# Softmax attention over 1,024 keys: two heads' score products in one round, value products in halves of a group

**Profiler page.** How to read it: one execution, slowest core, us unless ns; L and a number is a source line. 1 busy time by engine, 2 the same in 40 slices (tenths; PEclk the granted TensorE clock), 3 DMA queues, 4 the chain that set the end, 5 groups by cost and what they waited for, 6 DMA issues and landing times. The chain is left out here.

```text
span 1776.0 us, 31598 instructions; the slowest of 8 cores (1761.2 to 1776.0 us)
## 1 busy us (share of the span) xinstructions
PE 1516.0 (85%) x12514; PEld 867.3 (49%) x12514; DVE 1056.2 (59%) x1568; ACT 791.4 (45%) x1391; POOL 235.6 (13%) x218
## 2 busy tenths in 40 slices
PE   7999899489999999997687878779788787788785
PEld 3444499445555555554332632643463363265364
DVE  4824566355666566665757637727655764775664
ACT  4324455145655556554333324324344343444343
POOL 0002012300000000000104204202201211310310
PEclk9989999689999999999778989889899899899888
DMA  7001154120000000004013104102201301310300
GB/s 226 1 21 42 27 170 125 29 62 12 11 18 13 17 11 7 13 1 121 0 24 84 38 22 98 38 13 69 62 14 42 89 2 32 74 38 26 82 19 16
DMA packets 44382, 80.28 MB, mean 45 GB/s; under 512 B 9216, under 2 KB 28432, under 8 KB 42832
## 3 DMA queue, kind: packets, MB, share of 16 engines
q1 hardware_dynamic: 41872, 69.96, 14.4%
q0 software_dynamic: 2368, 8.29, 1.7%
HBM read 48.34 MB, written 5.24 MB: 30 GB/s over the span
## 5 line engine op out<-in xcount | busy, mean ns | idle before, releaser
L1667 DVE TENSOR_REDUCE l2a_top<-banks 128x1 f32<-128x1024 f32 x128 | 156.7, 1225 | 160.7 <-PE banks L1593 148.3
L1603 PEld LDWEIGHTS banks<-ident,l2a_p 128*128 128x128 f32 x1024 | 109.7, 141 | 100.0 <-ACT l2a_p L1723 69.7
L1723 ACT ACTIVATE l2a_p<-banks,l2a_top 128x1024 f32<-128x1024 f32 x128 | 142.7, 1115 | 15.4 <-DVE l2a_top L1667 4.5
L1593 PE MATMUL banks<-l2a_k,l2a_q 64*128 64x512 f32 x512 | 145.9, 648 | 2.0 <-PEq L1525 2.0
L1714 ACT COPY l2a_pt<-banks 128x512 f32<-128x512 f32 x128 | 75.0, 586 | 161.8 <-PE banks L1603 161.8
L1603 PE MATMUL banks<-ident,l2a_p 128*128 128x128 f32 x1024 | 139.9, 280 | 2.5 <-ACT l2a_p L1723 2.5
L1617 PE MATMUL banks<-l2a_pt,l2a_v 128*64 128x256 f32 x1024 | 137.4, 390 | 0.0
L2583 PE MATMUL banks<-l3f_sh,l3f_wq 128*128 128x512 f32 (+4 forms) x192 | 95.8, 583 | 25.9 <-issue 16.7
L2572 PE MATMUL banks<-l3f_sq,l3f_heads 128*16 128x512 f32 (+4 forms) x192 | 85.7, 530 | 9.5 <-ACT l3f_sq L2553 9.5
L1676 DVE COPY l2a_pt<-banks 128x512 f32<-128x512 f32 x128 | 87.1, 680 | 3.4 <-PE banks L1603 3.4
L1617 PEld LDWEIGHTS banks<-l2a_pt,l2a_v 128*64 128x64 f32 x1024 | 63.6, 136 | 51.9 <-issue 25.3
(11 more groups left out here) (431 smaller groups left out, 2909.5 us busy)
## 6 DMA issues: line engine op xcount, KB each, us to landing
l3f_rot<-l3f_straight SPq DMA_DIRECT2D x64, 128.0 KB, 2.3
l3f_wq<-in_l3f_wqk SPq DMA_DIRECT2D x7, 1024.0 KB, 5.8
moe_ew<-in_moe_experts SPq DMA_DIRECT2D x16, 386.0 KB, 5.6
l3f_rot<-l3f_straight SPq DMA_DIRECT2D x48, 104.0 KB, 2.2
l3f_rot<-l3f_straight SPq DMA_DIRECT2D x48, 96.0 KB, 2.2
l2a_q<-l2a_q SPq DMA_DIRECT2D x32, 128.0 KB, 2.3
l3f_wv<-in_l3f_wv SPq DMA_DIRECT2D x7, 512.0 KB, 6.1
l3f_wo<-in_l3f_wo SPq DMA_DIRECT2D x7, 512.0 KB, 3.7
```

The lines of the kernel that those rows point to most:

```text
L1593: ins = pe.matmul(k.bank[:, 2 * (u % 2) + c, :], b.q[r, h ^ c, P * qi:P * qi + P], b.k[r, h, :], start=True, stop=True)
L1603: ins = pe.transpose(k.bank[:, 4 + half, P * c:P * c + P], p[:, u % 2, at:at + P], k.ident[:, :])
L1667: dve.tensor_reduce(top[:, u % 4:u % 4 + 1], two(2 * (u % 2)), AX.X, ALU.max, negate=True).then_inc(S["top"], 1)
L1723: act.activation(p[:, u % 2, :], two(2 * (u % 2)), ACT.Exp, bias=top[:, u % 4:u % 4 + 1], accum_out=total[:, m % 2, i:i + 1]).then_inc(S[" ...
```

**Old kernel.**

| what | before |
|---|---|
| time, median of 3 runs | 1780.79 us |
| span of the profiled execution (its slowest core) | 1776.0 us |
| TensorE matmul busy, whole span | 1516.0 us (85%) |
| VectorE, ScalarE, GpSimd busy, whole span | 1056.2, 791.4, 235.6 us |
| stage of the change | 375.7 to about 816 us |

**Computes.**

```python
Q = (X @ Wq).reshape(n, s, NUM_HEADS, KEY_WIDTH)
K = (X @ Wk).reshape(n, s, NUM_HEADS, KEY_WIDTH)
V = (X @ Wv).reshape(n, s, NUM_HEADS, VALUE_WIDTH)
inv_sqrt_d = 1.0 / math.sqrt(KEY_WIDTH)
raw_attn = jnp.einsum('bshe,bthe->bsth', Q, K * inv_sqrt_d)
attn = jax.nn.softmax(raw_attn, axis=2)
A = jnp.einsum('bsth,bthe->bshe', attn, V).reshape(n, s, NUM_HEADS * VALUE_WIDTH)
...
xq = fp4_quant_dequant(x)
```

**Patch.** Units are paired into 64 rounds, each of both heads on the same 128 queries. TensorE's order in a round is: the scores of both units, half of the value products of the group before, turn of the first unit, a projection task, turn of the second unit, and in every second round the turning of the shares. Values are projected in four tasks of two tiles instead of two of four, so that each round but those of the last pair has a task. VectorE takes both maxima, then a quantisation step, an inversion or a division, then both copies; ScalarE takes both exponentials, then the copies. The two ScalarE operations of the quantiser (sign and size) go to two rounds. Counts that the semaphores wait for follow the new order of tasks.

```diff
-    AHEAD = 2
-    plan = {0: ("queries", 0), 2: ("queries", 1), 4: ("keys", 0), 6: ("keys", 1), 8: ("values", 0), 10: ("values", 1)}
+    ROUNDS, EACH = U // 2, PER // 2
+    SLICE = ROUNDS // ffn.SLICES
+    plan = (("queries", 0), ("queries", 1), ("keys", 0), ("keys", 1), *(("values", n) for n in range(4)))
...
+    made, shared, order = {}, {}, 0
+    for v in range(ROUNDS):
+        e, n = divmod(v, EACH)
+        if e + 1 < PAIRS:
+            made[v], order = order, order + 1
+        if v >= 2 and v % 2 == 0:
+            shared[v // 2 - 1], order = order, order + 1
+    shared[GROUPS - 1] = order
...
-                    share_of = KT // GROUP
-                    for u in range(AHEAD):
-                        scores(u)
-                    for u in range(U):
-                        turn(u)
-                        if u in tasks:
-                            make(u)
-                        if u >= GROUP:
-                            weigh(u // GROUP - 1, range(share_of * (u % GROUP), share_of * (u % GROUP) + share_of))
-                        if u + AHEAD < U:
-                            scores(u + AHEAD)
+                    for v in range(ROUNDS):
+                        scores(2 * v)
+                        scores(2 * v + 1)
+                        if v >= 2:
+                            weigh(v // 2 - 1, range(KT // 2 * (v % 2), KT // 2 * (v % 2) + KT // 2))
+                        turn(2 * v)
+                        if v in made:
+                            make(v)
+                        turn(2 * v + 1)
+                        if v >= 2 and v % 2 == 0:
+                            shares(v // 2 - 1)
...
-                    for u in range(U):
-                        greatest(u)
-                        if u:
-                            keep_turned(u - 1)
-                        if u % GROUP == 0 and u:
-                            invert(u // GROUP - 1)
-                        if u % GROUP == 0 and u >= 2 * GROUP:
-                            divide(u // GROUP - 2)
-                        if u in QUANTISE:
-                            g, n = QUANTISE[u]
+                    for v in range(ROUNDS):
+                        greatest(2 * v)
+                        greatest(2 * v + 1)
+                        if v % 2 == 0 and v:
+                            invert(v // 2 - 1)
+                        if v in QUANTISE:
+                            g, n = QUANTISE[v]
                             ffn.qz.vector_step(dve, own, n, g, ffn.slice(g))
-                    keep_turned(U - 1)
+                        if v % 2 and v >= 3:
+                            divide(v // 2 - 1)
+                        keep_turned(2 * v)
+                        keep_turned(2 * v + 1)
...
-                    for u in range(U):
-                        if u:
-                            keep_turned(u - 1)
-                        exponent(u)
-                        if u - 1 in tasks:
-                            keep(u - 1)
-                        if u in SIGN:
-                            ffn.qz.scalar_sign(act, SIGN[u], ffn.slice(SIGN[u]))
+                    for v in range(ROUNDS):
+                        exponent(2 * v)
+                        exponent(2 * v + 1)
+                        if v in SIGN:
+                            g, n = SIGN[v]
+                            (ffn.qz.scalar_sign, ffn.qz.scalar_size)[n](act, g, ffn.slice(g))
+                        keep_turned(2 * v)
+                        if v in made:
+                            keep(v)
+                        keep_turned(2 * v + 1)
+                        if v >= 2 and v % 2 == 0:
+                            keep_shares(v // 2 - 1)
```

More of the change, by code:

```diff
@@ L1404, in scalar_sign, with scalar_size @@
         act.activation(b["sign"][:, 0:F], b["a"][:, 0:F], ACT.Sign).then_inc(self.S["signed"], 1)
+    def scalar_size(self, act, j, x):
+        b, nb, blocks, wide = self.views(j, x)
+        F = x.shape[1]
+        act.wait_ge(self.S["a"], j + 1)
         act.activation(b["t"][:, 0:F], b["a"][:, 0:F], ACT.Abs).then_inc(self.S["signed"], 1)
@@ L1457, in wide_attention @@
     GROUPS = U // GROUP
-    AHEAD = 2
     HALVES = 2
-    QUANTISE = {PAIRS * PER // ffn.SLICES * g + 4 * n + 6: (g, n) for g in range(ffn.SLICES) for n in (*Quantiser.SCALE, *Quantiser.ROUND)}
-    SIGN = {PAIRS * PER // ffn.SLICES * g + 4 * Quantiser.SCALE[-1] + 8: g for g in range(ffn.SLICES)}
-    plan = {0: ("queries", 0), 2: ("queries", 1), 4: ("keys", 0), 6: ("keys", 1), 8: ("values", 0), 10: ("values", 1)}
+    ROUNDS, EACH = U // 2, PER // 2
+    SLICE = ROUNDS // ffn.SLICES
+    QUANTISE = {SLICE * g + 2 * n + (2 if n in Quantiser.SCALE else 4): (g, n) for g in range(ffn.SLICES) for n in (*Quantiser.SCALE, *Quantiser.ROUND)}
+    SIGN = {SLICE * g + 2 * Quantiser.SCALE[-1] + 3 + n: (g, n) for g in range(ffn.SLICES) for n in range(2)}
+    plan = (("queries", 0), ("queries", 1), ("keys", 0), ("keys", 1), *(("values", n) for n in range(4)))
     def unit(u):
@@ L1467, in unit, with made_until @@
         return e, n // GROUP * GQ + n % GROUP // 2, n % 2
-    tasks = {}
-    for u in range(U):
[L1471 to L1479, removed]
+    made, shared, order = {}, {}, 0
[6 more added lines that the diff above has]
+    shared[GROUPS - 1] = order
+    def made_until(e, kind, of):
+        return made[EACH * e + plan.index((kind, of))] + 1
     with ExitStack() as ctx:
@@ L1504, in project_keys, with project_values @@
                 return ins
-            def project_values(pe, b, half, bank):
-                for i in range(4):
-                    at = P * (4 * half + i)
+            def project_values(pe, b, first, count, bank):
+                for i in range(count):
+                    at = P * (first + i)
                     ins = pe.matmul(k.bank[:, bank, P * i:P * i + P], k.xn[:, at:at + P], b.wt[:, 2, :], start=True, stop=True)
@@ L1516, in keep_keys, with keep_values @@
                 return act.copy(b.k[:, h, :], k.bank[:, bank, :])
-            def keep_values(act, b, half, bank):
-                return act.copy(b.v[:, 4 * half:4 * half + 4, :].rearrange("p a b -> p (a b)"), k.bank[:, bank, :])
+            def keep_values(act, b, first, count, bank):
+                return act.copy(b.v[:, first:first + count, :].rearrange("p a b -> p (a b)"), k.bank[:, bank, 0:P * count])
             def swap(sp, b, half, done):
@@ L1547, in _ @@
                     for half in range(HALVES):
-                        project_values(pe, bufs[0], half, 4 + half).then_inc(S["v"], 1)
+                        project_values(pe, bufs[0], 4 * half, 4, 4 + half).then_inc(S["v"], 1)
                     ffn.by_token(pe, 6)
@@ L1572, in _ @@
                         for half in range(HALVES):
-                            sp.wait_ge(S["kept"], tasks_until(e, 2 * half))
+                            sp.wait_ge(S["kept"], made_until(e, "queries", half))
                             swap(sp, bufs[b], half, S[f"swapped_{b}"])
                         if e + 3 < PAIRS:
-                            sp.wait_ge(S["made"], tasks_until(e, 10))
+                            sp.wait_ge(S["made"], made_until(e, "values", 3))
                             given.load_pair(sp, slice(e + 3, e + 4), b, S[f"loaded_{b}"])
@@ L1588, in scores @@
                         if e and u == PER * e:
-                            pe.wait_ge(S["kept"], tasks_until(e - 1, 6))
+                            pe.wait_ge(S["kept"], made_until(e - 1, "keys", 1))
                             pe.wait_ge(S[f"swapped_{e % 2}"], 32 * HALVES * (e // 2 + 1))
@@ L1611, in weigh @@
                             if m * GROUP % PER == 0 and m:
-                                pe.wait_ge(S["kept"], tasks_until(m * GROUP // PER - 1, 10))
+                                pe.wait_ge(S["kept"], made_until(m * GROUP // PER - 1, "values", 3))
                             if m:
@@ L1622, in shares @@
                     def shares(m):
+                        pe.wait_ge(S["kept"], shared[m])
                         pe.wait_ge(S["spread"], m + 1)
@@ L1625, in shares, with make @@
                             ins = pe.transpose(k.bank[:, 7, P * i:P * i + P], wide[:, m % 2, 2 * i:2 * i + 2, :].rearrange("p a b -> p (a b)"), k.ident[:, :])
[L1626 to L1630, removed]
+                        ins.then_inc(S["made"], 1)
+                    def make(v):
+                        e = v // EACH + 1
+                        kind, of = plan[v % EACH]
                         b = bufs[e % 2]
[L1632 to L1636, removed]
+                        if made[v]:
+                            pe.wait_ge(S["kept"], made[v])
+                        if kind == "queries":
                             if e >= 3 and of == 0:
@@ L1642, in make @@
                         else:
-                            ins = project_values(pe, b, of, 7)
+                            ins = project_values(pe, b, 2 * of, 2, 7)
```

(67 more changed lines are left out.)

**Forecast.** The prediction took TensorE to bound the stage, with savings only in passages between whole-array and part-array matmuls. From 1781 us it took 32 us saved and added 10 us lost, giving 1759 us, range 1742 to 1785.

**Effect.** Change in run time: -0.47%.

The median after the change is 1772.79 us (1770.19 to 1817.46 us, 14 runs) against 1780.78 us before (14 runs of the same series): a ratio of 0.9953, 95% interval 0.9939 to 0.9968. The kernel is faster by 0.5%: the medians differ by 8.0 us, and the ratio means 8.4 us. Chips of these runs gave one die a lower granted clock in many executions; such runs are left out of the ratio.

What follows compares the result with a forecast made beforehand.

Steps and rivals of the forecast that it cites:

- TensorE bounds the stage: In the stage's windows TensorE is always busy at full clock, VectorE and ScalarE under two thirds; no matmul is removed.
- A passage between whole-array and part-array work: TensorE switching between whole-array and half-array matmuls costs 0.17 to 0.19 us; about 2.8 saved per round, 32 us over 64.
- The first turn fits narrowly: A round's first turn needs 1.22 + 1.12 us and some 0.2 us hand-over; scores and values cover about 2.8 us.
- The second turn waits for ScalarE's copy: ScalarE copies the first turned half behind its second exponential: no wait after long tasks, 0.15 us after values, 0.7 us without task.
- the 10 us: Total loss counted against the saving: second-turn waits together with start, end and the quantiser's steps.
- forecast 22 us: Net kernel gain forecast: 32 us saved on passages, 10 us lost, taking 1781 to 1759 us.
- The chances: Whole kernel: faster by over 1% 0.53, within 1% 0.34, slower by over 1% 0.13.
- The strongest way to slower: Merging passages saves nothing and both turns wait 0.3 us each round for exponential and copy: 1800 us or so.

**Why the prediction was right in its direction and wrong in its size.**

The main cause of the outcome: the new order saved nearly the passages that were forecast, some 30 us, but new waits ahead of the second turn of a round gave back 17 us and the ends of the stage 2.6. The stage, from the first score matmul to the last value product, went from 444.2 to 434.3 us. Turning each unit into its own banks, which takes most of those waits away, brought it to 421.1 us.

- **TensorE bounds the stage, and the gain must come from between its matmuls.** Right. The matmuls are the same, and the stage became 9.9 us shorter.
- **A passage between whole-array and part-array work costs 0.17 to 0.19 us, 2.8 of them are saved in a round, 32 us in all.** Right in mechanism and in the price of one; the count was slightly high. A round saves three passages, but keys projected between the two turns put two back, in two rounds of eight, so it is 2.5 in a round with tasks and 3 without. Eight rounds in the middle of the stage went from 55.65 to 53.26 us, and 4 x 0.31 us of that are waits behind values tasks: 3.6 us saved by 20 passages, 0.18 us each. Seven such stretches give 25.4 us. Four units without task went from 12.61 to 12.99 us with two waits of 0.74 us, so 1.1 us were saved, 4.4 us in the last pair of heads: 29.8 us together. With two passages more in each unit of the old kernel its stage grew from 444.2 to 481.2 us, 0.15 us for each.
- **The first turn fits narrowly.** Right. In a round that had no value products to do, the first turn began 3.69 us after the scores; with them it begins after 3.79 us. So the exponential is there 0.1 us early.
- **The second turn waits for ScalarE's copy: nothing behind a long task, 0.15 us behind a values task, 0.7 us in rounds without task.** This is the term that was mis-sized. Behind a values task it was 0.31 us, 28 times, 8.7 us instead of 4.2. Without a task it was 0.74 us, 5.9 us instead of 5.6. The cause was half right: the prediction saw ScalarE's second exponential as what holds the copy back. When VectorE made that copy, with no exponential ahead of it, the turns moved only from 1.57 to 1.50 us apart. Allowing for VectorE's slower copy (0.69 us against 0.57), the exponential adds some 0.19 us to each wait, an estimate from those rows. The rest is the round trip through the bank that both turns share: half a turn, the copy and its signal.
- **Quantiser steps, start and end are in the 10 us.** They weren't: the waits above took those 10 us alone. In the four rounds in which ScalarE has a sign or size operation, that operation stands ahead of the copy, and the rounds took 7.37 and 7.59 us instead of 6.55 and 7.07: 2.7 us. The saved 29.8 us less 8.7, 5.9 and 2.7 leave 12.5 us, and 9.9 were measured. The other 2.6 us lie at the start and the end of the stage. Of them 1.0 us is in the last 32 value products: on five of eight cores these ran at a granted clock of 0.5, in 5.2 to 5.4 us instead of 3.7. The rest is not split.

So of the forecast 22 us the stage lost 2 to the count of the passages and 10 to waits and ends. The chances leaned to a gain of over 1% because these were put at 10 us and not at 20; the outcome lay within 1%. The strongest way to slower that was named had passages that cost nothing and waits of 0.3 us in both turns of each round. The first turn did not wait; the second waited 0.3 us for the copy, in 28 of 64 rounds; and the passages did cost. Its sum was off as well, if each of the two turns waits 0.3 us: in 64 rounds that is 38 us, which gives 1819 us and not 1800.

**What to carry to other kernels.**

Group TensorE's work by whether it uses the whole array or parts of it. Each change of kind cost 0.15 to 0.20 us here, whatever the dependencies.

When work is grouped so, the same buffer is reused at once: two turns through one pair of banks stand a full round trip apart (fill half, copy, signal: 1.5 us with VectorE's copy, 1.57 us with ScalarE's behind an exponential), and whatever doesn't fill it is idle. Price that round trip before the change, for each kind of filler, or give the second its own banks: scores that have been read are free to be written.

A filler that is shorter than the wait costs nothing, so a task taken out of it saves nothing.

**What the runs showed that I had not expected.**

GpSimd's copy that spreads the shares got slower for a reason outside its own work: it always took 0.40 us before, and up to 1.36 us after.

That instruction in the kernel before (count, then ns minimum, median, maximum):

```profile
L1762 POOL COPY l2a_wide<-l2a_sum x32: 395/400/402, 390.9 to 815.5; 128x256 f32<-128x256 f32 x32
```

And in the kernel after:

```profile
L1769 POOL COPY l2a_wide<-l2a_sum x32: 393/1080/1361, 395.6 to 806.9; 128x256 f32<-128x256 f32 x32
```

No copy took the median: it lies between two kinds. Of the 32 copies 12 took 0.40 us, four 0.80 us and 16 1.36 us.

In the new order the copy is released just ahead of a quantiser step on VectorE. Two of these, timeline of the kernel after:

```profile
463.93 0.69 DVE L1387 TENSOR_SCALAR fp_z_a<-fp_z_t 128x1072 f32<-128x1072 f32 x1
...
464.07 0.80 POOL L1769 COPY l2a_wide<-l2a_sum 128x256 f32<-128x256 f32 x1 [14.04 <-DVE l2a_sum L1687]
```

```profile
503.26 1.25 DVE L1391 SCALAR_TENSOR_TENSOR fp_z_q<-fp_z_t,fp_z_q 128x1072 f32<-128x1072 f32 x1
...
503.41 1.36 POOL L1769 COPY l2a_wide<-l2a_sum 128x256 f32<-128x256 f32 x1 [11.99 <-DVE l2a_sum L1687]
```

All 16 copies of 1.36 us stand beside a step with two inputs, the four of 0.80 us beside a step with one (L1387, L1389), and all 20 end 0.26 us behind that step. Beside the other step with one input, a maximum (609.79 to 611.03), the copy took 0.40 us from 609.93. The page "SBUF — State Buffer" of the Trainium skill, section SBUF: two separate sides, says that a GpSimd operation that reads SBUF and a VectorE operation with two SBUF inputs shut each other out for the whole instruction. The rows with two inputs agree, but no run isolated it; what holds back the four copies beside a step with one input stays open. The slower copy costs nothing inside the stage, since the shares are turned much later; the last copy, for which TensorE does wait, took 0.40 us.
